# A state-space layer with a feed-forward layer on one core: 1 - lambda and the feed-forward variance move to ScalarE, ten products of the state with C go to VectorE, and the order of the steps is new

## What was changed

`1 - lambda` was `(1 + exp(lam_in))` to the power -1: an exponential on ScalarE, then an addition and a power on GpSimd. It becomes `exp(-softplus(lam_in))`, two activations on ScalarE, the softplus beside the softplus of `dt`. The feed-forward's inner variance, `max(mean of squares - mean squared, 0)`, was three operations on GpSimd for each half chunk; it becomes a Square and two Relu activations on ScalarE inside `hidden_factors`. `DVE_PAIRS` has ten pairs of a chunk's 32 in place of nine. The tables of steps and of PSUM banks hold new numbers; the long `FILLS` table and the removed declarations are left out below.

```diff
-DVE_PAIRS = ((3, 4), (6,), (2, 4, 5, 6), (1, 5))
+DVE_PAIRS = ((2, 4), (1, 6), (1, 4, 5, 6), (1, 3))
...
 PE_AT = {
-    "dn0": (54, 54, 55), "dn1": (62, 64, 65), "sq0": 56, "sq1": 66,
+    "dn0": (55, 55, 55), "dn1": (63, 64, 65), "sq0": 56, "sq1": 65,
 }
 ACT_AT = {
-    "ssm_rows": -17, "fac_x": -23, "fac_bc": -12, "fac_attn": 42, "fac_ffn": 46, "fac_hid0": 58, "fac_hid1": 67,
-    "fac_last0": 58, "fac_last1": 68, "norm_x": -23, "move_x": -21, "silu_x": -18, "lam": -11, "turned": -13,
-    "qdiag": -6, "soft": -15, "sines": -12, "rows": -7, "diag0": 1, "diag1": 4, "w0": 3, "w1": 10, "w2": 21, "w3": 24,
-    "g0": 15, "g1": 19, "g2": 27, "g3": 36, "silu_z": 8, "ffn_norm": 46, "move_h": 48, "up00": 50, "up01": 52,
-    "up02": 50, "up03": 52, "gelu0": 54, "sq0": 56, "up10": 59, "up11": 61, "up12": 62, "up13": 58, "gelu1": 62,
-    "sq1": 66,
+    "ssm_rows": -17, "fac_x": -23, "fac_bc": -13, "fac_attn": 42, "fac_ffn": 44, "fac_hid0": 57, "fac_hid1": 68,
+    "fac_last0": 58, "fac_last1": 70, "norm_x": -23, "move_x": -22, "silu_x": -18, "lam": -11, "turned": -13,
+    "qdiag": -6, "soft": -15, "sines": -11, "rows": -8, "diag0": 1, "diag1": 5, "w0": 3, "w1": 7, "w2": 22, "w3": 23,
+    "g0": 19, "g1": 19, "g2": 30, "g3": 36, "silu_z": 8, "ffn_norm": 46, "move_h": 48, "up00": 49, "up01": 51,
+    "up02": 52, "up03": 54, "gelu0": 54, "sq0": 56, "up10": 57, "up11": 60, "up12": 61, "up13": 59, "gelu1": 62,
+    "sq1": 65,
 }
 DVE_AT = {
-    "nmr_x": -23, "nmr_ffn": 46, "x_stats": -23, "ssm": -16, "sums": -12, "cum": -12, "lambda": -7, "w0": -6,
-    "q0": -1, "w1": 2, "q1": 4, "w2": 7, "q2": 7, "w3": 17, "q3": 18, "blast": 24, "attn_sum": 43, "hid0": 57,
-    "hid_out0": 58, "hid1": 67, "hid_out1": 68, "last_sum0": 58, "last_sum1": 70,
+    "nmr_x": -23, "nmr_ffn": 46, "x_stats": -24, "ssm": -16, "sums": -12, "cum": -12, "lambda": -8, "w0": -3,
+    "q0": -3, "w1": 3, "q1": 5, "w2": 7, "q2": 9, "w3": 15, "q3": 21, "blast": 24, "attn_sum": 43, "hid0": 57,
+    "hid_out0": 57, "hid1": 67, "hid_out1": 69, "last_sum0": 58, "last_sum1": 70,
 }
 POOL_AT = {
-    "om": -9, "bc": -15, "scale_bc": -12, "angles": -13, "rope": -11, "hid0": 57, "hid1": 66,
+    "bc": -14, "scale_bc": -13, "angles": -13, "rope": -12,
 }
 SP_AT = {
-    "x": -25, "rows": -10, "pieces": -8, "blast": 20, "res": 47, "out": 77,
+    "x": -28, "rows": -17, "pieces": -13, "blast": 18, "res": 36, "out": 64,
 }
 
 
...
@@ -874,9 +873,15 @@
                 read(ins, f"ht{half}", TAIL)
 
             def hidden_factors(c, half):
-                _, _, rstd2, nmr2 = small["hidden"]
+                _, mv2, rstd2, nmr2 = small["hidden"]
                 sl = slice(2 * half, 2 * half + 2)
-                w.wait_ge(s_hid_var, 2 * c + half + 1)
+                w.wait_ge(s_var["hidden"], 2 * c + half + 1)
+                step(e.activation(nmr2[:, 0, sl], mv2[:, sl, 0], ACT.Square))
+                after_step()
+                for j in range(2 * half, 2 * half + 2):
+                    ins = e.activation(nmr2[:, 0, j:j + 1], nmr2[:, 0, j:j + 1], ACT.Relu, scale=-1.0, bias=mv2[:, j, 1:2])
+                step(ins)
+                after_step()
                 if c:
                     wait_read(w, f"dn{half}a", c - 1)
                     wait_read(w, f"dn{half}b", c - 1)
@@ -989,6 +994,8 @@
                     ins = e.activation(dt_of(c, m), ps[:, :], ACT.Softplus, scale=w_dt_sb[:, m:m + 1],
                                        bias=b_dt_sb[:, m:m + 1])
                 read(ins, "dtp", c)
+                wait_read(w, "ssm", c)
+                e.activation(lam_e[:, :], ssm[:, :, 2 * NS + 1], ACT.Softplus).then_inc(s_lam, 1)
                 e.preload_act_table_set(SCAN_TABLE)
 
             def move_h(c):
@@ -1000,10 +1007,12 @@
                     read(e.activation(h_t[:, i, :], ps[:, :], ACT.Identity, scale=ln1_g_sb[:, i:i + 1],
                                       bias=ln1_b_sb[:, i:i + 1]), f"ht{i}", c)
 
-            def lam_exp(c):
-                wait_read(w, "ssm", c)
-                w.wait_ge(s_om, c)
-                e.activation(lam_e[:, :], ssm[:, :, 2 * NS + 1], ACT.Exp).then_inc(s_lam, 1)
+            def one_minus_lambda(c):
+
+                w.wait_ge(s_lam, c + 1)
+                if c:
+                    wait_read(w, "ncs", c - 1)
+                e.activation(om[:, :], lam_e[:, :], ACT.Exp, scale=-1.0).then_inc(s_om, 1)
 
             def move_dt(c):
 
@@ -1123,7 +1132,7 @@
                 for c in due(s, ACT_AT["move_h"]):
                     move_h(c)
                 for c in due(s, ACT_AT["lam"]):
-                    lam_exp(c)
+                    one_minus_lambda(c)
                 for c in due(s, ACT_AT["ssm_rows"]):
                     move_ssm(c)
                 for c in due(s, ACT_AT["soft"]):
@@ -1598,25 +1607,6 @@
                 e.tensor_tensor(ring[:, p % RING, :, :], ring[:, p % RING, :, :], bcb[:, 2 * i:2 * i + 2, 1, :],
                                 ALU.mult).then_inc(s_p_pool, 1)
 
-            def hidden_var(c, half):
-                _, mv2, _, nmr2 = small["hidden"]
-                sl = slice(2 * half, 2 * half + 2)
-                w.wait_ge(s_var["hidden"], 2 * c + half + 1)
-                w.wait_ge(s_rstd["hidden"], 2 * (c - 1) + half + 1)
-                step(e.tensor_tensor(nmr2[:, 0, sl], mv2[:, sl, 0], mv2[:, sl, 0], ALU.mult))
-                after_step()
-                step(e.tensor_tensor(nmr2[:, 0, sl], mv2[:, sl, 1], nmr2[:, 0, sl], ALU.subtract))
-                after_step()
-                e.tensor_scalar(nmr2[:, 0, sl], nmr2[:, 0, sl], 0.0, None, ALU.max).then_inc(s_hid_var, 1)
-
-            def one_minus_lambda(c):
-                w.wait_ge(s_lam, c + 1)
-                if c:
-                    wait_read(w, "ncs", c - 1)
-                step(e.tensor_scalar(om[:, :], lam_e[:, :], 1.0, None, ALU.add))
-                after_step()
-                e.tensor_tensor(om[:, :], om[:, :], minus_one[:, :], ALU.pow).then_inc(s_om, 1)
-
...
@@ -1716,15 +1706,11 @@
-            step(e.memset(minus_one[:, :], -1.0))
-            after_step()
             for s in range(FIRST, TAIL_STEP):
                 if 0 <= s + U_AHEAD < NCH * STEPS:
                     make_u(s + U_AHEAD)
                 if 0 <= s < NCH * STEPS and not on_dve(s):
                     make_p(s)
-                for c in due(s, POOL_AT["om"]):
-                    one_minus_lambda(c)
                 for c in due(s, POOL_AT["bc"]):
                     norm_bc(c)
                 for c in due(s, POOL_AT["scale_bc"]):
@@ -1733,13 +1719,6 @@
                     angles(c)
                 for c in due(s, POOL_AT["rope"]):
                     rope(c)
-                for half in range(2):
-                    for c in due(s, POOL_AT[f"hid{half}"]):
-                        hidden_var(c, half)
-
-            hidden_var(TAIL - 1, 1)
-            for half in range(2):
-                hidden_var(TAIL, half)
```

More of the change, by code:

```diff
@@ L20 @@
 SCAN_TABLE = "natural_log_exp_and_others"
-DVE_PAIRS = ((3, 4), (6,), (2, 4, 5, 6), (1, 5))
+DVE_PAIRS = ((2, 4), (1, 6), (1, 4, 5, 6), (1, 3))
 FILLS = (
[4 rows of a table removed]
-    ("px3", -19, 3), ("prep_w", -20, 2), ("prep_bias", -11, 3), ("prep_mean", 3, 3), ("r34", -18, 0), ("dtp", -16, 0),
[4 rows of a table removed]
[4 rows of a table added]
+    ("px3", -20, 3), ("prep_w", -22, 2), ("prep_bias", -10, 3), ("prep_mean", 0, 3), ("r34", -18, 0), ("dtp", -16, 0),
[4 rows of a table added]
 )
@@ L183, in block_kernel @@
         om = sb("om", [P, NJ])
-        minus_one = sb("minus_one", [P, NJ])
         eps_sb = sb("eps_sb", [P, 3])
@@ L244, in block_kernel @@
         s_nmr = {n: semaphore("s_nmr_" + n) for n in ("x", "ffn")}
-        s_hid_var, s_ms, s_rms = semaphore("s_hid_var"), semaphore("s_ms"), semaphore("s_rms")
+        s_ms, s_rms = semaphore("s_ms"), semaphore("s_rms")
         s_om, s_before = semaphore("s_om"), semaphore("s_before")
```

## What the kernel has to compute

```python
# attention half, D_INNER = 512, D_STATE = 16
x_path, z = split(x @ W_in.T);  x_path = silu(x_path)
ssm = x_path @ W_x.T                       # B, C, dt_in, lam_in
Bn, Cn = rmsnorm(B + B_bias), rmsnorm(C + C_bias)
dt = softplus(dt_in * W_dt + b_dt);  lam = sigmoid(lam_in)
Br, Cr = rope(Bn, angles), rope(Cn, angles)    # angles = cumsum(mean(dt)) * freqs
dA = exp(A * dt)
u = (1 - lam) * dt * dA * Bx_prev + lam * dt * Bx      # Bx = Br * x_path
h = dA * h + u                              # over 4096 positions, 512 x 16 states
y = (sum_n(h * C) + x_path * D) * silu(z);  x = x + layernorm(y @ W_out.T)
# feed-forward half, hidden 1024
h = gelu(layer_norm(x) @ w1q.T + b1);  out = layer_norm(h) @ w2q.T + b2
x = x + layernorm(out)
```

## Where the time went without the edit

| | before |
|---|---|
| time, median of 3 | 2330.99 us (2329.17 to 2332.02) |
| profiled execution, its own time | 2334.04 us |
| profiled execution, span | 2332.2 us |
| busy: POOL, PE, DVE, ACT | 2097.3, 1932.4, 1900.5, 1648.8 us |
| granted TensorE clock, mean | 0.945 of full speed |

### Profiler output for the unedited kernel

One profiled execution on the slowest core, in us unless ns is written; L12 is line 12 of the kernel. 1 busy time (PEld: TensorE's weight loads), 2 busy tenths in 40 slices (PEclk: granted clock), 3 DMA queues, 4 the chain that ended last, 5 costly groups with the idle time before them and its releaser, 6 DMA issues. The chain is left out here.

```text
span 2332.2 us, 33155 instructions
## 1 busy us (share of the span) xinstructions
PE 1932.4 (83%) x11490; PEld 1583.6 (68%) x11490; DVE 1900.5 (81%) x3365; ACT 1648.8 (71%) x3022; POOL 2097.3 (90%) x1509
## 2 busy tenths in 40 slices
PE   4676988888888888888888898888889888888787
PEld 2555676766767676676777777677676767667676
DVE  4878879798888879888887887879888887888861
ACT  4464776768677686877778687776868777686555
POOL 1799999999999999999999999999999999999960
PEclk8787999999999999999999999999999999999899
DMA  2304031040402104040220404013040401304000
GB/s 79 146 1 155 1 127 38 9 156 1 146 19 98 67 1 164 1 146 19 74 91 1 156 9 146 19 56 109 1 146 19 142 23 43 122 1 146 19 1 18
DMA packets 71545, 158.29 MB, mean 68 GB/s; under 512 B 11601, under 2 KB 37713, under 8 KB 71121
## 3 DMA queue, kind: packets, MB, share of 16 engines
q1 hardware_dynamic: 71376, 156.18, 19.4%
HBM read 146.71 MB, written 9.44 MB: 67 GB/s over the span
## 5 line engine op out<-in xcount | busy, mean ns | idle before, releaser
L1591 POOL TENSOR_TENSOR ring<-ws_sb,bcb 128x1024 f32<-128x1024 f32 x448 | 1057.6, 2367 | 9.6 <-DMA bcb<-rows 9.6
L1598 POOL TENSOR_TENSOR ring<-ring,bcb 128x1024 f32<-128x1024 f32 x368 | 869.0, 2363 | 52.3 <-DVE state L1246 52.0
L907 ACT ACTIVATE psum_da<-dt,a_sb 128x512 f32<-128x512 f32 x896 | 594.4, 685 | 280.7 <-DVE ring L1234 223.2
L1234 DVE TENSOR_TENSOR_SCAN ring<-psum_da,state,ring 128x512 f32<-128x512 f32 x532 | 652.2, 1267 | 25.4 <-ACT psum_da L907 22.3
L608 PE MATMUL psum_y<-ident,ring 128*128 128x128 f32 x4096 | 540.0, 280 | 73.2 <-POOL ring L1598 72.1
L608 PEld LDWEIGHTS psum_y<-ident,ring 128*128 128x128 f32 x4096 | 481.7, 144 | 144.1 <-POOL ring L1598 94.2
L1234 DVE TENSOR_TENSOR_SCAN psum_da<-psum_da,state,ring 128x512 f32<-128x512 f32 x252 | 324.0, 1286 | 49.1 <-POOL ring L1591 46.6
L652 PE MATMUL psum_f<-h_t,w_sb 128*128 128x256 f32 x1000 | 247.6, 395 | 22.9 <-DVE ws_sb L1283 11.0
L662 PE MATMUL psum_f<-w_sb,wide 128*128 128x257 f32 x960 | 225.7, 385 | 18.5 <-ACT wide L1050 18.5
L652 PEld LDWEIGHTS psum_f<-h_t,w_sb 128*128 128x128 f32 x1000 | 187.4, 196 | 63.2 <-DVE ws_sb L1283 13.7
L662 PEld LDWEIGHTS psum_f<-w_sb,wide 128*128 128x128 f32 x960 | 178.1, 192 | 44.7 <-ACT wide L1050 22.0
(11 more groups left out here) (235 smaller groups left out, 3057.9 us busy)
## 6 DMA issues: line engine op xcount, KB each, us to landing
bcb<-rows SPq DMA_DIRECT2D x224, 512.0 KB, 5.6
x_in<-x SPq DMA_DIRECT2D x17, 512.0 KB, 5.3
bcb<-rows SPq DMA_DIRECT2D x32, 256.0 KB, 4.2
x<-x SPq DMA_DIRECT2D x15, 512.0 KB, 3.8
out<-x SPq DMA_DIRECT2D x15, 512.0 KB, 2.8
w_sb<-w SPq DMA_DIRECT2D x2, 1024.0 KB, 9.5
w_in_sb<-w_in SPq DMA_DIRECT2D x1, 1024.0 KB, 5.6
rows<-rows_sb SPq DMA_DIRECT2D x16, 64.0 KB, 1.6
```

Source lines behind the costliest of these rows:

```text
L907: e.activation(dst, dt_of(c, m), ACT.Exp, scale=a_sb[:, m, 2 * i + a:2 * i + a + 1]).then_inc(s_da, 1)
L1234: e.tensor_tensor_scan(dst, in0, in1, 0.0 if first(c) else state[:, m, n:n + 1], ALU.mult, ALU.add).then_inc(s_scan, 1)
L1591: e.tensor_tensor(ring[:, p % RING, :, :], wb, bcb[:, 2 * i:2 * i + 2, 0, :], ALU.mult).then_inc(s_u, 1)
L1598: e.tensor_tensor(ring[:, p % RING, :, :], ring[:, p % RING, :, :], bcb[:, 2 * i:2 * i + 2, 1, :], ALU.mult).then_inc(s_p_pool, 1)
```

## Timing with the edit

Run time went down by 2.2%.

| | before | after |
|---|---|---|
| median | 2330.4 us (2329.2 to 2332.0, 4 runs) | 2279.9 us (2276.9 to 2281.3, 4 runs) |
| profiled execution, span | 2332.2 us | 2279.5 us |
| granted TensorE clock, mean | 0.945 | 0.966 |

The ratio is 0.9781, 95% interval 0.9764 to 0.9798: 50 us faster. The page of the kernel after has these lines, busy time and share of the span by engine, and the shares of the span in the chain that ended last.

What follows compares the result with a forecast made beforehand. The prediction took GpSimd, 95% busy in mid-run, to bound the kernel: 77 us off it, 3 in the tail, leaves 74, less 12 for waits is 62, so 2331 less 62 is 2269 us, range 2243 to 2312 us.

Steps and rivals of the forecast that it cites:

- GpSimd sets the pace: Middle windows, 2080 us together: GpSimd busy 95%, against 85% for VectorE and TensorE, so work removed there shortens the kernel.
- The terms of the sum: Whole kernel: 77 us off GpSimd, 3 in the tail, leaves 74; 12 given back for waits makes 62.
- 77 us off GpSimd: GpSimd, whole run: pairs 37.8 us, power with its addition about 20 us, variance operations about 19 us.
- 27 us on VectorE less a reduction: VectorE: two products and two state copies per moved pair add 27 us, less the reduction they replace.
- 23 us on ScalarE: ScalarE: three small activations per half chunk, 20 us, and one more per chunk, 3 us.
- The steady stretch: Mid-run: about 2010 us in place of 2080, with VectorE then busy for 89% and TensorE for 87%.
- 74 less 12 is 62: Kernel end: 74 us gained, 12 given back for growing waits of the short ring of seven pairs.
- The new order of steps, taken as neutral but for the risk: Step order in each chunk: no gain of its own in the sum; it appears only in the 2353 us slower case.
- The ten pairs: GpSimd, 16 chunks: one pair fewer in each, at 2.363 us, takes off 37.8 us.
- The strongest other side: Before exponentials and scans: added waits cost GpSimd 6 us a chunk, 96 less 74, 2353 us; slower by over 0.2%: 0.08.

## Review

### Why the prediction was right or wrong

The changed kernel took 2279.9 us (ratio 0.9781, 0.9764 to 0.9798). The forecast was 2269 us, 2243 to 2312: the direction and the size were right, the reason for them was not, so that the size came out near was in good part luck.

**GpSimd sets the pace, so what is taken off it comes off the end.** This is the step that failed. GpSimd was 95% busy in mid-run, and yet with the two moves to ScalarE alone, which take 40 us from it, the kernel took 2335.3 us (ratio 1.0007, 0.9996 to 1.0018), and its wait for VectorE grew from 52 to 81 us. With the changed kernel's power put back on GpSimd, 20 us more for it, the kernel took 2281.6 us. A busy share near 95% said that GpSimd seldom stops; it did not say that others wait for it. It paces only the stretches of each chunk in which it runs without a gap and VectorE waits for what it makes; elsewhere it waits behind VectorE, and work put on it or taken off it there only changes that wait. The Trainium skill (Perfetto Trace Analysis, section Identifying the Most-Contended Engine) would have the engine with the highest occupancy optimised first. Here the runs disagree: 40 us off that engine alone moved nothing. The Trainium skill (Perfetto Trace Analysis, section Optimization Strategy) would look in a stretch for the gaps of the engine that is being optimised, and for what ends them. Here that step would have led on: GpSimd's longer gaps in mid-run were ended by VectorE (42.0 us before its product with C and 19.4 us before the rotations' angles), and the gain lay in VectorE's own waits.

**The terms of the sum.** The work was sized well: 77 us off GpSimd was forecast, its busy time fell by 70.5; 27 us on VectorE less a reduction was forecast, 25.0 came; 23 us on ScalarE, 25.3 came. (The steady stretch was put at about 2010 us; 2080 less the forecast's own 62 is 2018, which changes nothing.) What was wrong is their weight on the end, 1 for GpSimd and nearly 0 for the rest. "74 less 12 is 62" came within 12 us of the 50 measured. By arithmetic the span falls by GpSimd's lost work less the growth of its idle time, here 70.5 less 17.8, whatever the cause; the forecast put that growth at 12 us. With the two moves alone the growth ate the whole 40 us, and what kept it small in the changed kernel was the new order.

**The new order of steps, taken as neutral but for the risk.** It was the larger part of the change. The tables alone made the old code 9 us slower (2341.9), and the code alone, moves and ten pairs, was 28 us slower than before (2360.6); together they are 50 us faster, so the tables are worth 81 us to the new code.

**The main cause.** No one part made the gain; it came from a new order that only the new code can use. VectorE works in a fixed order and scans nothing while it stands in front of a result of another engine. With the old code the new tables shorten such waits (for the input norm's factor 49.5 to 15.0 us, for the last factor 25.8 to 5.5, for TensorE's sums of squares 65.9 to 23.6, for the product that makes the weights 20.3 to 2.3, for the scan inputs that TensorE makes 46.8 to 7.2), lengthen others (the gate's 9.3 to 35.3, the cumulated dt's 12.7 to 24.8), and put two new ones there, 35.0 us for `1 - lambda` (0.2 before) and 44.4 for the variance's factor (7.1 before), because GpSimd takes up its two operations for `1 - lambda` and its three for the variance only behind the 2.36 us products in its own queue. In the changed kernel ScalarE takes the variance of a chunk's first half up 0.03 us after VectorE has handed the sums over, and VectorE's waits for the two results are none and 27.9 us. With the moves the tables gave 2296.6 us, 45 us less than the tables alone, and 41 of them are in the two steps where these waits were. Of the two moves it is the variance that carries this. With the power at a step where nobody waits for it, one step earlier, the tables alone still took 2340.7 us, and the changed kernel 2281.6 with the power back on GpSimd. These two, 59 us apart, differ in the variance's engine and in the set of ten pairs, which is worth 13 to 17 us; the 42 us or more that are left are over twice the 19 us of work that the variance was for GpSimd, so GpSimd's load can't account for them.

**The ten pairs.** Forecast as 38 us off GpSimd, less waits. The new set gave 13 to 17 us under the new tables (2296.6 to 2279.9) and cost 25 to 34 under the old ones. What decides is which pairs are VectorE's: with the old tables, both moves and ten pairs, two pairs moved within their blocks brought 2360.6 down to 2328.6 us, with the same load on all engines, and 5 to 7 us under the moves with nine pairs. The larger part of this, 24 us, came from a single pair: GpSimd made the product of step 27, where it had stood idle for 4.0 us behind VectorE's waits, and no longer that of step 29, which lies in the stretch that it paces without a gap.

**The strongest other side** was that the new order puts added waits in front of scans, 2353 us. It did add some in the changed kernel too (VectorE's wait for TensorE ahead of the gate rose from 9.3 to 39.2 us), but took more away; on balance only the old code lost by it, and 9 us.

**The clock.** The mean granted clock rose from 0.945 to 0.966. It did not make the gain: the tables alone had 0.955 and were slower, the two moved pairs had 0.948 and were 32 us faster than the same kernel at 0.944, and steps with the same order last the same to 0.02 us at all of these clocks.

**Left open.** Which entries of the tables bring their part of the gain was not tried one by one, nor the new tables with the old code and the hidden norm one step later, nor the variance alone on ScalarE, nor the 6 us by which the first chunk got shorter with the ten pairs.

### What to carry to other kernels

A high busy share tells which engine is nearly full, not which one is waited for: before pricing work that is taken off an engine, look in the stretch where it lies for who waits for that engine, and for its own idle time just behind. A tiny operation on a busy in-order engine costs its place in the queue, here 2.7 us in the queue for 0.6 us of work (the variance on GpSimd, under the new tables with the power one step earlier), and moving it pays when another engine stands waiting for it. A change of code and the order of steps belong together; tried apart, each part of a good change can look like a loss.

### What the runs showed of the hardware

- The power of 128x4 elements took GpSimd 1041 ns; an addition of that size took it 232 ns and a sum 200 ns. `exp(-softplus)` took ScalarE 217 and 189 ns.
- Relu and Square on ScalarE brought no table load, nor did the second softplus: the loads by line (31, 31 and eight times 16) are as before the change.
- A tiny VectorE operation can be held up until a product of GpSimd's ends. The scan of 128x4 elements with both inputs in SBUF, VectorE's L1398 before and L1407 after, took 226 to 228 ns in the six chunks in which no product of GpSimd's ran beside it, and 392 to 1370 ns in the other 26 of the two traces; all 26 ended 0.02 to 0.03 us after the product. In the kernel after, an operation of 128x8 elements from SBUF to SBUF took 2354 ns (the same line's 128x4 and 128x1 ones took 170 and 153), from 73.96 to 76.31 us, beside a product from 73.95 to 76.29 us. That the two engines exclude each other there is inferred from these ends; no run took the product away.
